# The beginning of two wide attention layers: a shorter run of unread products, another order of VectorE's and ScalarE's work, and one projection moved between two score tiles

### What does this kernel compute?

```
def _cross_attention(q_in, kv_in, wq, bq, wk, bk, wv, bv, wo, bo, bias_k, bias_v):
    qh = (q_in @ wq + bq).reshape(b, q_len, H, K)          # H = 16, K = 128
    kh = (kv_in @ wk + bk).reshape(b, t, H, K)
    vh = (kv_in @ wv + bv).reshape(b, t, H, K)
    kh = concatenate([kh, bias_k], axis=1)                 # one learned key and value more
    vh = concatenate([vh, bias_v], axis=1)
    logits = einsum('bqhk,bthk->bhqt', qh, kh) / sqrt(K)
    weights = softmax(logits, axis=-1)
    return einsum('bhqt,bthk->bqhk', weights, vh).reshape(b, q_len, H * K) @ wo + bo
...
h = _layer_norm(x, ln1_scale, ln1_offset)
x = res + _cross_attention(h, xf_1, wq1, ...)
h = _layer_norm(x, ln2_scale, ln2_offset)
x = res + _cross_attention(h, xf_2, wq2, ...)
```

### What does the change do?

Of the unread products only the 6 behind the turning stay. The second layer's turning goes to banks 0 and 2 instead of 0 and 1. The first two heads' queries start on the first half of the features as soon as its high part is there. The third head's queries go to the bank of the first head's. The second head's score tiles are split, and the fourth head's projection stands between them. VectorE and ScalarE follow: the first keys' low part is written ahead of the normalised rows' low parts, the first values are taken behind the first maxima (first layer) or ahead of the first queries (second layer), and the second head's first maximum stands ahead of the first head's division.

```diff
--- before.py
+++ after.py
@@ -1428,7 +1428,7 @@
     CTX = 6
     QK = 3
     LATE = 4
-    FILL = (12, 6)
+    FILL = 6
 
     def __init__(self, k, banks, shared, grouped, weights, sems, single, X, c_parts, context, ident, ones, cols, vrows, rows_ready,
                  bo, bo_in, loads_more, pool_more):
@@ -1462,7 +1462,7 @@
         self.rec = k.sb("wide_rec", [P, 2, 2])
         self.normed = []
         for layer in range(2):
-            self.normed.append(Norm(k, f"wide{layer}_norm", X, NT, hT, ident, self.psS[:, 0:KC], 1e-5,
+            self.normed.append(Norm(k, f"wide{layer}_norm", X, NT, hT, ident, self.psS[:, 0:KC + layer:1 + layer], 1e-5,
                                     cols[layer]["scale"], cols[layer]["offset"], parts=self.h_parts,
                                     tiles_of=self.normed[0] if layer else None))
 
@@ -1473,13 +1473,18 @@
 
         layer, i = h // self.H, h % self.H
         return 18 * layer + {("k", 0): 1, ("k", 1): 1, ("k", 2): 2}.get((kind, i), i + 3)
+
+    def lowered(self, kind, h):
+
+        layer, i = h // self.H, h % self.H
+        return 19 * layer + i + (1 if kind == "k" else 4)
 
     def place(self, kind, h):
 
         i = h % self.H
         if kind == "k":
             return self.psT[:, 0:S] if i == 2 else self.psQ[:, i * S:(i + 1) * S]
-        return (self.psO, self.psS[:, (2 * h) % self.RING], self.psQ)[i][:, 0:S]
+        return (self.psO, self.psS[:, (2 * h) % self.RING], self.psO)[i][:, 0:S]
 
     def first_values(self, layer):
 
@@ -1610,7 +1615,7 @@
             last = self.together(h0)[-1]
             weights_ready(last)
             if h0 == H:
-                pe.wait_ge(s.qk_lo, self.job("qk", H - 1))
+                pe.wait_ge(s.qk_lo, self.lowered("qk", H - 1))
             if h0 == H + 2:
                 pe.wait_ge(s.pt_lo, H)
             for h in self.together(h0):
@@ -1621,25 +1626,29 @@
             heads = range(h0, h0 + 2)
             if h0:
                 pe.wait_ge(s.x_added, 1)
-            pe.wait_ge(self.normed[h0 // H].high_ready, KC)
-            for h in heads:
-                project(h, 0, self.place("q", h), h_parts, LOW_LAST[0:2])
+            for c in range(KC):
+                pe.wait_ge(self.normed[h0 // H].high_ready, c + 1)
+                for h in heads:
+                    for x in range(2):
+                        o = h % 2 * 2 * D + c * D
+                        nc.tensor.matmul(self.place("q", h), w.qkv[h // 2 % w.QKV_RING][:, x, o:o + P],
+                                         h_parts[0][:, c, :], start=(c, x) == (0, 0), stop=False)
             pe.wait_ge(self.normed[h0 // H].parts_ready, KC)
             for h in heads:
                 project(h, 0, self.place("q", h), h_parts, LOW_LAST[2:]).then_inc(s.qk_done, 1)
 
         def third_queries(h):
-            pe.wait_ge(s.qk_lo, self.job("k", h - 2))
+            pe.wait_ge(s.qk_lo, self.lowered("q", h - 2))
             project(h, 0, self.place("q", h), h_parts, LOW_LAST).then_inc(s.qk_done, 1)
 
-        def fill(n):
+        def fill(n, h0):
 
             for i in range(n):
-                nc.tensor.matmul(psS[:, 2, 0:S], c_parts[0][:, 0, 0:P], c_parts[0][:, 0, 0:S], start=True, stop=True)
+                nc.tensor.matmul(self.place("q", h0 + 1), c_parts[0][:, 0, 0:P], c_parts[0][:, 0, 0:S], start=True, stop=True)
 
         def queries_and_keys(h):
             weights_ready(h)
-            pe.wait_ge(s.qk_lo, self.job("qk", h) - 1)
+            pe.wait_ge(s.qk_lo, self.lowered("q", h - 2) if h % H == 3 else self.lowered("qk", h - 1))
             project(h, 1, psQ[:, S:2 * S], c_parts, LOW_LAST)
             project(h, 0, psQ[:, 0:S], h_parts, LOW_LAST).then_inc(s.qk_done, 1)
 
@@ -1659,10 +1668,10 @@
                                                stop=(x, y, c) == (1, 0, KC - 1))
             ins.then_inc(s.v_done, 1)
 
-        def score(h):
-            pe.wait_ge(s.qk_lo, self.job("q", h))
+        def score(h, qts=(0, 1)):
+            pe.wait_ge(s.qk_lo, self.lowered("q", h))
             pe.wait_ge(s.extra_key, h + 1)
-            for qt in range(2):
+            for qt in qts:
                 n = 2 * h + qt
                 if n >= RING:
                     pe.wait_ge(s.normed, n - RING + 1)
@@ -1721,16 +1730,19 @@
         values(1)
         for layer in range(2):
             h0 = H * layer
-            fill(self.FILL[0])
             self.normed[layer].tensor(pe)
-            fill(self.FILL[1])
+            fill(self.FILL, h0)
             first_queries(h0)
             for i in range(H + 2):
-                if i < H:
+                if i == 1:
+                    score(h0 + 1, (0,))
+                    queries_and_keys(h0 + 3)
+                    score(h0 + 1, (1,))
+                elif i < H:
                     score(h0 + i)
                 if i == 0:
                     third_queries(h0 + 2)
-                if 3 <= i + 2 < H:
+                if 4 <= i + 2 < H:
                     queries_and_keys(h0 + i + 2)
                 if 1 <= i <= H:
                     turn(h0 + i - 1)
@@ -1741,7 +1753,7 @@
                 for g in self.values_at(layer, i):
                     values(g)
                 if layer == 1 and i == H - 1:
-                    pe.wait_ge(s.qk_lo, self.job("qk", h0 + H - 1))
+                    pe.wait_ge(s.qk_lo, self.lowered("qk", h0 + H - 1))
                     self.single.keys(pe, psQ)
                 if layer == 1 and i == H:
                     pe.wait_ge(s.v_taken, w.ALL)
@@ -1780,8 +1792,8 @@
             nc.scalar.copy(self.v[:, g % 2, 0].rearrange("p t n -> p (t n)"), self.v_full[:, g % 2]
                            ).then_inc(s.v_hi, 1)
 
-        def exponentials(h):
-            for qt in range(2):
+        def exponentials(h, qts=(0, 1)):
+            for qt in qts:
                 n = 2 * h + qt
                 act.wait_ge(s.maxed, n + 1)
                 nc.scalar.activation(psS[:, n % RING, 0:self.KS], psS[:, n % RING, 0:self.KS], ACT.Exp,
@@ -1809,15 +1821,22 @@
             high("q", h0)
             high("q", h0 + 1)
             first, second = self.first_values(layer)
-            high_v(first)
+            if layer == 1:
+                high_v(first)
             for i in range(H + 2):
-                if i < H:
+                if i == 0:
+                    exponentials(h0)
+                    if layer == 0:
+                        high_v(first)
+                    exponentials(h0 + 1, (0,))
+                    high("q", h0 + 2)
+                    high_qk(h0 + 3)
+                    exponentials(h0 + 1, (1,))
+                elif 2 <= i < H:
                     exponentials(h0 + i)
-                if i == 0:
-                    high("q", h0 + 2)
-                if i == (1, 4)[layer]:
+                if i == (2, 4)[layer]:
                     high_v(second)
-                if 3 <= i + 2 < H:
+                if 4 <= i + 2 < H:
                     high_qk(h0 + i + 2)
                 if 1 <= i <= H:
                     high_turned(h0 + i - 1)
@@ -1839,14 +1858,12 @@
         qk, psQ, psS, psT, psC, psV, psO = self.qk, self.psQ, self.psS, self.psT, self.psC, self.psV, self.psO
 
         def low(kind, h0):
-            heads = self.together(h0) if kind == "k" else (h0,)
-            dve.wait_ge(s.qk_hi, self.job(kind, heads[-1]))
-            for h in heads:
+            for h in (self.together(h0) if kind == "k" and h0 >= H else (h0,)):
+                dve.wait_ge(s.qk_hi, self.job(kind, h))
                 to = slice(S, 2 * S) if kind == "k" else slice(0, S)
-                ins = nc.vector.scalar_tensor_tensor(out=qk[:, h % QK, 1, to], in0=self.place(kind, h),
-                                                     scalar=self.column("bq", h), in1=qk[:, h % QK, 0, to].bitcast(F32),
-                                                     op0=ALU.add, op1=ALU.subtract)
-            ins.then_inc(s.qk_lo, 1)
+                nc.vector.scalar_tensor_tensor(out=qk[:, h % QK, 1, to], in0=self.place(kind, h),
+                                               scalar=self.column("bq", h), in1=qk[:, h % QK, 0, to].bitcast(F32),
+                                               op0=ALU.add, op1=ALU.subtract).then_inc(s.qk_lo, 1)
 
         def low_qk(h):
             dve.wait_ge(s.qk_hi, self.job("qk", h))
@@ -1865,8 +1882,8 @@
             nc.vector.tensor_tensor(self.v_full[:, g % 2].rearrange("p (t n) -> p t n", t=NT),
                                     self.value_bank(g).rearrange("p (t n) -> p t n", t=NT), row, ALU.add).then_inc(s.v_taken, 1)
 
-        def top(h):
-            for qt in range(2):
+        def top(h, qts=(0, 1)):
+            for qt in qts:
                 n = 2 * h + qt
                 dve.wait_ge(s.scored, n + 1)
                 nc.vector.tensor_reduce(self.nmax[:, n % 4:n % 4 + 1], psS[:, n % RING, 0:self.KS], AXX, ALU.max,
@@ -1897,26 +1914,36 @@
 
         for layer in range(2):
             h0 = H * layer
```

(28 more changed lines are left out.)

### What does the profiler show before the change?

How to read it: one execution, slowest core, us unless ns; L and a number is a source line. 1 busy time by engine, 2 the same in 40 slices (tenths; PEclk the granted TensorE clock), 3 DMA queues, 4 the chain that set the end, 5 groups by cost and what they waited for, 6 DMA issues and landing times. The chain is left out here.

```text
span 325.3 us, 6697 instructions; the slowest of 8 cores (321.6 to 325.3 us)
## 1 busy us (share of the span) xinstructions
PE 290.8 (89%) x2340; PEld 259.2 (80%) x2340; DVE 211.4 (65%) x578; ACT 199.2 (61%) x538; POOL 152.7 (47%) x198
## 2 busy tenths in 40 slices
PE   7889998987999999999689999999979888888766
PEld 7667776776989999999587999998868667665455
DVE  0499999578877887875778788788340143877320
ACT  8599999356566676663667567766353332686242
POOL 7365950745866777886157687745300202000000
PEclk9999999999999999999999999999999996999969
DMA  5699357235654665565317639990300006100000
GB/s 139 172 335 323 126 183 219 66 99 176 167 186 152 226 211 176 179 216 174 135 49 227 202 124 276 256 292 11 121 3 0 0 2 189 69 0 2 3 0 16
DMA packets 10514, 44.75 MB, mean 138 GB/s; under 512 B 1137, under 2 KB 2161, under 8 KB 9202
## 3 DMA queue, kind: packets, MB, share of 16 engines
q1 hardware_dynamic: 7890, 30.17, 29.5%
q0 software_dynamic: 2448, 13.63, 14.1%
q10 hardware_dynamic: 144, 0.52, 0.7%
HBM read 44.19 MB, written 0.13 MB: 136 GB/s over the span
## 5 line engine op out<-in xcount | busy, mean ns | idle before, releaser
L1787 ACT ACTIVATE banks<-banks,wide_nmax 128x257 f32<-128x257 f32 x64 | 28.4, 444 | 42.4 <-DVE wide_nmax L1872 42.4
L1394 POOL TENSOR_TENSOR wide_qkv<-wide_qkv_full,wide_qkv 128x768 fp32r<-128x768 f32 x22 | 40.1, 1850 | 0.2
L1548 POOL TENSOR_TENSOR shared<-wide_v_full,shared 128x512 fp32r<-128x512 f32 x16 | 20.6, 1286 | 27.8 <-ACT shared L1780 27.8
L1670 PE MATMUL banks<-shared 128*128 128x258 f32 x192 | 29.4, 286 | 4.2 <-DVE wide_Pr L1882 2.5
L975 ACT ACTIVATE gqa_Sm<-gqa_Sm,gqa_nmax 128x256 f32<-128x256 f32 x64 | 31.9, 502 | 1.5 <-DVE gqa_nmax L1089 1.3
L1695 PE MATMUL banks<-shared 128*128 128x256 f32 x192 | 30.3, 294 | 0.0
L1670 PEld LDWEIGHTS banks<-shared 128*128 128x128 f32 x192 | 25.3, 189 | 5.2 <-DVE wide_Pr L1882 2.9
L1882 DVE TENSOR_SCALAR wide_Pr<-banks,wide_rec 128x256 f32<-128x256 f32 x64 | 28.0, 480 | 1.1
L1712 PE MATMUL banks<-wide_wo,wide_ctxT 128*128 128x256 f32 x192 | 26.1, 283 | 0.8 <-DVE wide_ctxT L1893 0.8
L1377 POOL TENSOR_TENSOR wide_wo<-wide_wo_full,wide_wo 128x512 fp32r<-128x512 f32 x16 | 20.6, 1287 | 11.8 <-ACT wide_wo L1373 11.7
L1712 PEld LDWEIGHTS banks<-wide_wo,wide_ctxT 128*128 128x128 f32 x192 | 23.8, 188 | 2.8 <-issue 1.5
(11 more groups left out here) (249 smaller groups left out, 757.0 us busy)
## 6 DMA issues: line engine op xcount, KB each, us to landing
wide_qkv_full<-in_qkv SPq DMA_DIRECT2D x16, 768.0 KB, 5.2
wide_qkv<-in_qkv POOLq DMA_DIRECT2D x11, 768.0 KB, 6.2
wide_wo_full<-in_wo SPq DMA_DIRECT2D x16, 256.0 KB, 4.2
wide_qkv_last<-in_qkv POOLq DMA_DIRECT2D x5, 768.0 KB, 6.1
value_rows<-in_bv SPq DMA_DIRECT2D x2, 1024.0 KB, 11.9
learned_value_rows<-in_bias_v SPq DMA_DIRECT2D x2, 1024.0 KB, 15.6
mlp_w<-in_w_fc SPq DMA_DIRECT2D x2, 1024.0 KB, 11.4
mlp_w<-in_mlp_w SPq DMA_DIRECT2D x2, 1024.0 KB, 8.1
```

The costliest lines, as they stand in the source:

```text
L1394: pool.tensor_tensor(self.qkv[g % self.QKV_RING][:, 1, piece], self.qkv_full[:, g % 2, piece], self.qkv[g % self.QKV_RING][:, 0, piece].bi ...
L1670: ins = nc.tensor.matmul(psS[:, n % RING, 0:self.KW], qk[:, h % QK, x, qt * P:(qt + 1) * P], qk[:, h % QK, y, S:S + self.KW], start=(x, y) ...
L1787: nc.scalar.activation(psS[:, n % RING, 0:self.KS], psS[:, n % RING, 0:self.KS], ACT.Exp, bias=self.nmax[:, n % 4:n % 4 + 1], accum_out=se ...
```

### How fast was the old version?

| | |
|---|---|
| time, median of 3 runs | 326.76 us (326.29 to 330.2) |
| span of the profiled execution, slowest core | 325.3 us (cores: 321.6 to 325.3) |
| TensorE busy | 290.8 us (89%) |
| VectorE busy | 211.4 us (65%) |
| ScalarE busy | 199.2 us (61%) |
| GpSimd busy | 152.7 us (47%) |
| unread products in the wide layers (L1638) | 36, 5.1 us |
| granted TensorE clock where both layers begin (66.5 to 86 and 153 to 172.5 us) | 1.00 |

### Faster or slower?

Faster: a run takes 1.1% less time than it did.

| | before | after |
|---|---|---|
| time, median of 12 runs each, measured side by side | 327.19 us | 324.51 us (322.66 to 325.81) |
| ratio, 95% interval | | 0.989 (0.986 to 0.992) |
| span of the profiled execution, slowest core | 325.3 us | 323.4 us (cores: 318.5 to 323.4) |
| TensorE busy | 290.8 us (89%) | 289.6 us (90%) |
| VectorE busy | 211.4 us (65%) | 211.7 us (65%) |

The account below looks back on a forecast made before the run. Where the change acts, it took both wide layers to be bound by a chain of hand-overs between engines, not TensorE's work. Gains of 0.95 + 0.7 + 0.1 + 0.5 - 0.3, about 2 us, gave 324.8 us, range 322.8 to 326.7 us.

Parts of the forecast that it names:

- The unread products: Ahead of the turning in both wide layers: without the twelve products it moves up about 0.95 and some 0.7 us.
- Queries begun on half the features: Start of the first queries: at most 0.1 us gained, since ScalarE's table load of 1.28 us stands before their first copy.
- The order behind the first scores: From first scores onward in both wide layers: net 0.5 us gained in the second, about 0.3 us lost in the first.
- the taking of the values: Ahead of the first maximum: it leaves, the second head's maximum enters, so the first division starts as late after the scores.
- the fourth head's projection: Second layer: fills TensorE's idle 1.25 us; the wait then returns at the third head's second score tile.
- The first layer earns less than the second: First layer, behind the first scores: two takings of values and their copies still in the chain cost about 0.3 us.
- The other side: Values' taking and copy, ahead of second head's division and fifth head's copy, lose 1.4 us or more per layer: 327.8 us.

### Why the time was forecast well and its parts less so

**What made the change.** Both wide layers, measured on VectorE from the start of the normalised rows to the addition of the layer's output into X, became shorter, by 1.54 and 2.15 us of some 84, because the chain of hand-overs at their beginnings became shorter; TensorE's and VectorE's busy times hardly moved (290.8 to 289.6 and 211.4 to 211.7 us). By differences of the layers' lengths between kernels, each row with those above it already in (what moved, then first and second layer, in us):

| | first | second |
|---|---|---|
| no unread products ahead of the turning (alone, on the kernel before) | 0.90 | 0.80 |
| queries begun on half the features, values taken elsewhere, third head's queries in another bank, first keys' low part earlier (together) | 0.45 | 0.60 |
| second head's first maximum and exponential ahead of the first division | 0.06 | 0.11 |
| fourth head's projection between the score tiles, with its high and low parts ahead of the second division | 0.13 | 0.64 |
| sum | 1.54 | 2.15 |

The largest single cause is the run of unread products: with the twelve products ahead of each turning gone and nothing else changed, the kernel took 0.9954 (0.9924 to 0.9984) of the time before, and the layers 1.70 us less of the 3.69. The other 1.99 us came from the order behind the turning. The 0.06 us in the third row is within what the cores differ by.

**The time.** The forecast was 324.8 us, about 2 us less than before; measured were 324.51 us, and a ratio of 0.989, which is 3.6 us (2.7 to 4.5). The direction and the range held, but the gain was put too low by almost half, so it is in part luck that the forecast time lies so near: the kernel before, 326.76 us in its first three runs, had a median of 327.19 us beside the changed one, and the two medians differ by 2.7 us only. The larger figure is the better one: the layers lost 3.7 us, and the median span of all cores in all runs was 319.6 us with the change against 323.7 and 323.4 us for the kernel before in two later series.

**The unread products, 0.95 and 0.7 us: right.** The forecast said that the turning of the normalised rows, queued on TensorE behind twelve products that nobody reads, would move up by the distance between the end of the normalised rows and its start (in the second layer 0.77 us by its own figures, put as some 0.7). Removed alone the products were worth 0.90 and 0.80 us. TensorE's granted clock was 1.00 over the beginnings of both layers on all cores without them, so nothing was paid for their absence there.

**Queries begun on half the features, at most 0.1 us: about right.** The first scores come 5.08 us after the start of the normalised rows of the second layer, against 5.22 us with the products alone removed, so 0.14 us with all that stands ahead of the scores; in the first layer the same is 5.09 against 5.15 us. ScalarE's table load of 1.28 us, the forecast's reason, does stand there, from 153.85 to 155.13 us, and the copies of the queries follow it. The Trainium skill's page "ScalarE: Activation LUTs", section "What ACT_TABLE_LOAD costs", gives about 1283 ns for it; the trace agrees with 1.28 us.

**The order behind the first scores, 0.2 us in sum: the step that failed.** The forecast gave it 0.5 us gained in the second layer and 0.3 us lost in the first. The same term measured about 0.6 us gained in the first layer and 1.2 in the second: the rows of the table below the first, less the 0.06 and 0.14 us ahead of the first scores. Two things were missed.

First, the taking of the values, moved away from ahead of the first maximum, was put at nothing, because the second head's first maximum takes its place ahead of the first division. That division indeed came only 0.08 us sooner after the first scores (2.66 against 2.74 us). But the second head's division then follows it after 2.55 us instead of 2.88, as one of its two exponentials is already done. With that maximum put behind the division again, the gain was paid at the first division (by its reciprocal 2.18 us after the scores, against 2.54 before) and the layers differed by 0.06 and 0.11 us only. The rows show where the gain arises: in the kernel before VectorE's taking of values and ScalarE's copy of them stood between the first scores and the first exponential, which started 160.28 - 158.79 = 1.49 us after the first scores of the second layer; without them there, and the maximum behind the division, it started 157.60 - 156.48 = 1.12 us after them (in the first layer 1.50 and 1.11 us). No run moved the values alone. The maximum's place decides mainly where this gain is paid, not whether.

Second, the fourth head's projection, moved between the second head's two score tiles, was priced by the wait of TensorE that it fills and the wait that returns. Both are there: 1.25 us became 1.04 us at the third head's second score tile. What earned is on VectorE. That the forecast's 0.5 us comes near the 0.64 us measured for this move in the second layer is luck. The fourth head's low part, 0.74 us, used to stand between the second head's division and the third head's maxima, and now, its projection being done sooner, it lies ahead of that division, in the wait for exponentials; the distance falls from 166.62 - 164.41 = 2.21 us to 162.93 - 161.54 = 1.39 us in the second layer. With this one instruction put behind the division, and TensorE's order left as changed, the second layer took 82.29 us, as with the whole projection moved back (82.30), against 81.66 with the change. With this instruction there and without it VectorE worked without a gap between division and maxima, so its own order, and not TensorE, set the distance. In the first layer the gain of the projection was 0.13 us.

VectorE is busy for 65% of the span, and still its order set this chain. The Trainium skill's page "Perfetto Trace Analysis", section "Optimizing Scalar/DVE Operations", says that where ScalarE and VectorE are not saturated but cause bubbles on others, breaking up instructions may let work be completed sooner. The trace agrees with the condition (65% busy, and TensorE waiting 1.25 us for the division); what was measured here is the order of whole instructions, and no run broke one up.

**The first layer earns less than the second: right, but as a smaller gain and not as a loss.** The forecast saw takings of values still in the first layer's chain and booked 0.3 us lost; the layer still gained 0.64 us beyond the unread products. The second taking (0.68 us on VectorE) holds the second head's division there, and TensorE waits 1.55 us for it. Moved behind the third head's maxima, it let the first layer shrink from 82.41 to 81.93 us, within 0.3 us of the second.

**The other side, 1.4 us lost in each layer through the values' taking and copy:** the forecast gave no rows for this price. The taking's delay in the first layer is real (0.48 us, by the run just named), but a third of that size; in the second layer no taking stands ahead of the second division, and that layer gained most.

What stays open: how the 0.45 and 0.60 us of the moves tried only together divide among them. The rows suggest 0.06 and 0.14 us ahead of the scores and some 0.37 us between the first scores and the first exponential in each layer, where the values stood, which leaves 0.1 us or less for the rest.

### What carries over to other kernels?

When a projection or a copy is moved into a wait, price it on every engine that touches its result: here, in the second layer, the filled wait of TensorE was worth nothing by itself, and the 0.74 us that left VectorE's stretch between a division and the next maxima, which the earlier projection made possible, were worth 0.63 us. An item taken off one place of a chain, whose place another item takes, is not lost: look one step further, where that other item is now missing. Products that only keep an engine busy are worth checking against the row that they hold up; here twelve of them cost 0.8 to 0.9 us a layer and the clock stayed at 1.00 without them.

### What did the runs show of the hardware that was not expected?

With the changed kernel's fourth head's low part alone put back behind the second head's division on VectorE, five of eight cores show a granted TensorE clock of 0.72 to 0.75 between 78 and 84 us, a mix of its 2.4 and 1.2 GHz levels, and a first layer about 1 us longer (83.43 to 83.60 against 82.50 us on the other three). On core 5, one of them, TensorE had waited 1.03 us until 78.25 us for the second division and 0.52 us until 79.39 us for the low part, and its products took longer from about 80.2 us on. On core 3, which stayed at 1.00, TensorE had the same two waits of 1.03 and 0.52 us, so the same small waits were followed by the lower clock on some cores and not on others. Nor does it belong to this edit alone: in the kernel before, with all its unread products, core 4 shows 0.76 in the same stretch and a first layer of 84.78 us against 83.95. What decides it was not found.

One core of the changed kernel lost 2.1 us of the second layer to a late load of weights: GpSimd waited 3.11 us for it, and TensorE 1.96 us for GpSimd. Longer layers on single cores stand in most of the profiles, which is why the layers were compared at the short end.
